# A causal mask as a GpSimd select on the probabilities in place of a TensorE product

## The chip, the core and the metric
The kernel runs on one core of a Trainium2 chip. The time is the device time of one execution in microseconds (us). A profiled execution gives the trace; its span runs from the first instruction to the last, and all moments below are counted from its start.

## What is computed
One decoder layer on x of 16 sequences (tiles) of 128 rows by 128 features, in this order: an attention block of three parts (a minimal gated recurrent unit, causal attention with 16 heads of 8 features, a gated feed-forward part, each behind an RMS norm and with a residual), a layernorm; a cross-attention to a context, a layernorm; a mixture of 8 experts of which each row uses 2, a layernorm. The part that matters here:

```python
scores = jnp.einsum('bhcqd,bhckd->bhcqk', qc, kk) / np.sqrt(Wd_)
mask = (kidx <= W + j) & (kidx >= j + 1) & ((kidx >= W) | (cidx > 0))
scores = jnp.where(mask[None, None], scores, jnp.finfo(scores.dtype).min)
attn = jax.nn.softmax(scores, axis=-1)
out = jnp.einsum('bhcqk,bhckd->bhcqd', attn, vv)
```

With 128 rows per sequence and a window of 128 this is plain causal attention within a tile: query q sees keys 0 to q.

## The kernel before
Each tile k of 128 rows goes through a long chain of pieces on five engines. The program is a loop over steps t, written out for each engine by hand: `run(t, lag, piece)` lets an engine do a piece for tile t - lag, so that one step holds pieces of about a dozen tiles. `pair` and `slow` do the same for pieces that run for two tiles in a step or pause in some steps, `once` for pieces of the setup. The order of the lines in an engine's `step` is the order of its queue, and an engine never overtakes: an instruction that waits holds all that stand behind it. Order between engines comes from semaphores alone; `after(engine, name, n)` makes an engine wait until semaphore `name` has counted to n.

The scores are made twice for each tile, in quarters of four heads, from bf16 parts of q and k that stand in stacks of 125 or 128 rows.

- First pass (`scores`, lines 616 to 628): queries on the partitions. VectorE takes each row's maximum (`maxima`, line 1129), GpSimd splits the negated maxima into three bf16 parts (`max_split`, lines 477 to 483, for the next tile than the one whose second pass is running), TensorE transposes them (`max_turn`, line 633), ScalarE copies them out, and a DMA puts them into the stack of q (`max_stack`).
- Second pass (`scores_turned`, lines 636 to 645): keys on the partitions, the maximum already subtracted through the stack's extra rows. Four matmuls fill one PSUM bank, one for each head of the quarter. ScalarE exponentiates the bank into `probs` (`exponentials`, line 915), 128 keys x 4 heads x 128 queries in f32 for each quarter, and the values products (`att_values`, line 655) multiply it with v.

The causal mask lies in two places. For queries 0 to 52 (MROWS is 53) it is in the stacks: 53 rows of their contraction hold the mask. For queries 53 to 127 the second pass adds a fifth matmul, the identity times the constant tile `below`, which holds -1e30 where the key lies after the query (line 645). In the first pass `above` does the same (line 628). Both tiles are made once by GpSimd (`causal_tiles`, lines 429 and 431), and the first scores wait for both (semaphore `causal`).

The quarters of one tile in TensorE's queue: quarters 0, 1 and 2 of the second pass stand in one step, then the values products of quarters 0 and 1, `max_turn` a few entries later, quarter 3 in the beginning of the next step, and after it the values products of quarters 2 and 3. The values products of quarter n wait for `att_p`, ScalarE's count of exponentials. ScalarE's exponentials of quarter n wait for the second pass's quarter n and for the values products of the tile before to have read that part of `probs`.

GpSimd's queue in a step, in order: the sum of expert terms (lines 492 and 495), a GRU decay (462), the powers for norms (437 and 439: a small multiply-add and a power, each time), a residual (472), the low part of q and k for the tile three ahead (`qk_low`, 488), the split of the maxima (477 to 483), a residual (467), powers, a GRU decay, powers. The layernorm powers are read by VectorE (line 1100), the others by ScalarE's normalizations.

Of the kernel before, what the change touches and what calls it, by code (L numbers as in the profile page):

```python
# [26 lines left out]
P = 128  # L27
# [8 lines left out]
MROWS = SROWS - QROWS  # L36
REPLICA_DMAS = 2 * 16 * PARTS
QUARTER = HEADS // 4
RING = 3
# [4 lines left out]
MASKED = -1e30  # L44
# [47 lines left out]
gru_ss gru_rs gru_xn gru_xT_ps gru_xT gru_gates_ps gru_tanh gru_xs gru_decay gru_scan gru_hT_ps gru_x1  # L92
qkv_ss qkv_rs qkv_xn qkv_xT_ps qkv_xT qkv_ps qkv_hi qkv_rest qkv_mid qkv_lo
max_scores_ps max_max max_parts max_mT_ps max_mT max_v_ps max_v
att_scores_ps att_p att_vT_ps att_vT att_o_ps att_rd att_o att_oT_ps att_oT att_y_ps att_x2
ffn_ss ffn_rs ffn_xn ffn_xT_ps ffn_xT ffn_gate_ps ffn_up_ps ffn_tanh ffn_t1 ffn_h ffn_x02 ffn_y_ps ffn_z
ffn_stats ffn_mv ffn_rs1 ffn_y1 ctx_T_ps ctx_T ctx_kv_ps ctx_kv
xat_xT_ps xat_xT xat_s_ps xat_sm xat_p xat_pT_ps xat_pT xat_rd xat_y1b xat_y_ps xat_z
# [9 lines left out]
def decoder_layer(nc, x, ctx, mask, w_mix, Wg, bg, Wv, bv, Wd, bd, w_attn, Wqkv, Wo, w_ffn, Wgate, Wup,  # L108
# [5 lines left out]
    with ExitStack() as stack:  # L114
        def sb(name, shape, dt=F32):
            return stack.enter_context(nc.sbuf_tensor(name, shape, dt))
# [24 lines left out]
        ident = sb("ident", [P, P])  # L141
        identb = sb("identb", [P, P], BF16)
        above = sb("above", [P, 4, P], BF16)
        below = sb("below", [P, 4, P], BF16)
        rows_q = sb("rows_q", [P, P], BF16)
        rows_k = sb("rows_k", [P, P], BF16)
        flat = sb("flat", [P, 2, P], BF16)
# [103 lines left out]
        def run(t, lag, piece, *more):  # L251

            k = t - lag
            if 0 <= k < TILES:
                piece(k, k % 2, *more)
# [145 lines left out]
        def _(pool):  # L401
# [23 lines left out]
            def causal_tiles():  # L425

                pool.wait_ge(S["const_pool"], 6)
                zeros = flat[:, 0:1, :].to_broadcast([P, 4, P])
                nc.gpsimd.affine_select(out=above[:], in_=zeros, compare_op=ALU.is_ge, fill=MASKED, base=0,
                                        pattern=[[0, 4], [-1, P]], channel_multiplier=1).then_inc(S["causal"], 1)  # L430
                nc.gpsimd.affine_select(out=below[:], in_=zeros, compare_op=ALU.is_ge, fill=MASKED, base=0,
                                        pattern=[[0, 4], [1, P]], channel_multiplier=-1).then_inc(S["causal"], 1)

            def power(src, dst, ready, k, rsd, scale, eps, tmp, used):

# [38 lines left out]
            def max_split(k, b):  # L474
# [7 lines left out]
                after(pool, "max_parts", 4 * k + 3)  # L482
                nc.gpsimd.tensor_tensor(nm_parts[:, b, 2, :], nm_rest[:, b, :], nm_parts[:, b, 1, :], ALU.subtract).then_inc(S["max_parts"], 1)

            def qk_low(k, b):
                after(pool, "qkv_mid", k + 1)
                after(pool, "parts_saved", 32 * (k - 1))
                nc.gpsimd.tensor_tensor(qk_parts[:, b, :, 2, :], qk_rest[:, b, :, :], qk_parts[:, b, :, 1, :], ALU.subtract).then_inc(S["qkv_lo"], 1)
# [8 lines left out]
            def step(t):  # L497
                run(t, 12, moe_add)
                pair(t, 2, 1, gru_decay)
                pair(t, 0, 0, gru_power)  # L500
                run(t, 8, ffn_power)
                run(t, 10, xat_residual)
                run(t, 3, qk_low)
                run(t, 5, max_split)
                run(t, 8, ffn_residual)
                run(t, 9, ffn_ln_power)
                run(t, 2, qkv_power)
                pair(t, 1, 0, gru_decay)
                run(t, 10, xat_ln_power)
                once(t, 0, row_patterns)  # L510
                pair(t, 0, 1, gru_power)
                once(t, 2, causal_tiles)
                run(t, 12, moe_ln_power)
# [4 lines left out]
        def _(pe):  # L518
# [97 lines left out]
            def scores(k, b, n):  # L616

                if k == 0 and n == 0:
                    pe.wait_ge(S["const_pool"], 4)
                    pe.wait_ge(S["causal"], 2)  # L620
                    pe.wait_ge(S["w_m0"], 1)
                if n == 0:
                    pe.wait_ge(S["stacked_%d" % (k % RING)], REPLICA_DMAS * (k // RING + 1))
                after(pe, "max_max", 4 * k + n)
                for h in range(QUARTER):
                    nc.tensor.matmul(ps_scores[:, h, :], q_stack[0:SROWS, k % RING, QUARTER * n + h, :],  # L626
                                     k_stack[0:SROWS, k % RING, QUARTER * n + h, :], start=(h == 0), stop=False)
                nc.tensor.matmul(ps_scores[:, :, MROWS + 1:P], identb[:], above[:, :, MROWS + 1:P], start=False, stop=True).then_inc(S["max_scores_ps"], 1)  # L628
# [7 lines left out]
            def scores_turned(k, b, n):  # L636
                if k == 0 and n == 0:
                    pe.wait_ge(S["w_m1"], 1)
                if n == 0:
                    pe.wait_ge(S["m_stacked_%d" % (k % RING)], 16 * (k // RING + 1))  # L640
                after(pe, "att_p", 4 * k + n)
                for j in range(QUARTER):
                    h = EIGHTS * (n // 2) + 2 * j + n % 2
                    nc.tensor.matmul(ps_probs[:, j, :], k_stack[:, k % RING, h, :], q_stack[:, k % RING, h, :], start=(j == 0), stop=False)  # L644
                nc.tensor.matmul(ps_probs[:, :, MROWS:P], identb[:], below[:, :, MROWS:P], start=False, stop=True).then_inc(S["att_scores_ps"], 1)  # L645

            def att_values(k, b, n):

                if n == 0:
                    after(pe, "max_v", k + 1)  # L650
                    bank_free(pe, k, "att_values")
                after(pe, "att_p", 4 * k + n + 1)
                r, t = n // 2, n % 2
                for j in range(QUARTER):
                    last = nc.tensor.matmul(view("att_values")[COLS * j:COLS * j + COLS, r, :], values[:, b, t, QUARTER * r + j, :],  # L655
# [691 lines left out]
```

## Time and profile before

| what | value |
|---|---|
| median of 3 runs | 254.05 us (253.26 to 254.32) |
| span of the profiled execution | 250.6 us |
| busy: TensorE, weight load | 223.3 us (89%), 181.3 us (72%) |
| busy: VectorE, ScalarE, GpSimd | 190.1 (76%), 175.9 (70%), 137.7 us (55%) |
| mask products of the second pass | 64, 293 ns each in the groups, 18.7 us |
| the four score matmuls of each quarter | 256, 219 ns each, 24.7 us |
| chain that ended last, shares | TensorE 75%, VectorE 7%, DMA 5% |

The busy time of TensorE counts each matmul from its start to its modelled end, and matmuls overlap. So its sum says that work was there, and what an instruction holds is read from the starts of its neighbours. The time of an execution is a few us above its span: it starts before the first instruction and ends after the last. A number such as 254.05 is the median of executions without a profile; the span is that of one execution with it.

### The profile page before, as it was taken

Reading aid. Unit: us, or ns where it says so; the run is one execution under the profiler, and the core shown is the slowest. Engines: PE = TensorE matmul, PEld = TensorE weight load, DVE = VectorE, ACT = ScalarE, POOL = GpSimd, SP = SyncE. Lnnn points to the kernel's source line nnn. Section 1 sums busy time; section 2 is a strip of 40 time slices with the busy share of each in tenths; the row PEclk is TensorE's granted clock in tenths of the full one; section 3 lists DMA queues with packets and bytes.
Section 4 is the critical chain, followed back from the end, with each engine's and each line's share of the span. In section 5 each row is a group of like instructions: output and inputs, shape, how many; then the busy total and the mean of one; then the engine's idle time right before and its main releaser. Section 6 shows DMA issues by size and latency. Waiting matters only on the chain.

```text
span 250.6 us, 7859 instructions
## 1 busy us (share of the span) xinstructions
PE 223.3 (89%) x2222; PEld 181.3 (72%) x2222; DVE 190.1 (76%) x695; ACT 175.9 (70%) x662; POOL 137.7 (55%) x367
## 2 busy tenths in 40 slices
PE   1887988999999999999999999999999999886640
PEld 1675877888889997878887887878887887663310
DVE  2266485576577577889898989898898978999864
ACT  4478998999867777686867778776756777653440
POOL 4356665554351825575664757575555546564542
PEclk9999999999999999999999999999999999999995
DMA  4793556533543233252323233342500000000000
GB/s 102 204 291 77 140 135 145 135 86 100 118 107 99 45 97 96 47 131 48 103 63 99 58 96 85 78 113 51 130 16 2 16 10 5 10 12 13 10 10 22
DMA packets 33707, 20.11 MB, mean 80 GB/s; under 512 B 20481, under 2 KB 31233, under 8 KB 33665
## 3 DMA queue, kind: packets, MB, share of 16 engines
q1 hardware_dynamic: 33232, 19.48, 31.3%
q8 instruction: 19, 0.31, 0.5%
q14 instruction: 24, 0.19, 0.3%
q10 hardware_dynamic: 432, 0.13, 0.2%
HBM read 14.16 MB, written 5.24 MB: 77 GB/s over the span
## 4 chain that ended last, share of the span: by engine, by line
PE 75%; DVE 7%; DMA 5%; SPq 4%; issue 4%; POOL 2%; ACT 1%; POOLq 0%; DVEq 0%; ACTq 0%
PE ps L688 11%; PE ps L756 8%; PE ps L655 7%; PE ps L577 7%; PE ps L703 6%; PE ps_probs L644 6%; PE ps_scores L626 6%; PE ps_probs L645 3%; PE ps_scores L628 3%; PE ps L606 3%; SPq L294 3%; PE ps L729 3%; PE ps L589 2%; DMA xbv_sb<-in_L_xattn_bv_dram 2%; DMA k_stack<-qk_scratch 1%
## 5 line engine op out<-in xcount | busy, mean ns | idle before, releaser
L1129 DVE TENSOR_REDUCE neg_max<-ps_scores 128x4 f32<-128x512 f32 x64 | 44.0, 688 | 18.0 <-PE ps_scores L628 17.4
L915 ACT ACTIVATE probs<-ps_probs 128x512 f32<-128x512 f32 x64 | 38.7, 605 | 2.8 <-PE ps_probs L645 2.3
L437 POOL TENSOR_SCALAR ms<-ss 128x1 f32<-128x1 f32 x48 | 10.5, 220 | 49.6 <-ACT junk L840 47.7
L756 PE MATMUL ps<-w_moe,y2T 128*128 128x512 f32 x64 | 32.9, 599 | 2.1 <-DVE z L1196 1.4
L688 PE MATMUL ps<-xT,guT 128*128 128x128 f32 x256 | 33.9, 276 | 0.4 <-ACT xT L939 0.4
L688 PEld LDWEIGHTS ps<-xT,guT 128*128 128x128 f32 x256 | 31.6, 192 | 0.8 <-ACT xT L939 0.8
L439 POOL TENSOR_TENSOR rs<-ms,neghalf 128x1 f32<-128x1 f32 x48 | 27.2, 568 | 4.0
L439 POOL TENSOR_TENSOR lrs<-ve,neghalf 128x1 f32<-128x1 f32 x48 | 26.3, 548 | 4.0
L626 PE MATMUL ps_scores<-k_stack,q_stack 125*128 125x128 bf16 x256 | 24.9, 219 | 0.8 <-DVE neg_max L1129 0.3
L644 PE MATMUL ps_probs<-q_stack,k_stack 128*128 128x128 bf16 x256 | 24.7, 219 | 0.3 <-DMA q_stack<-nmT 0.3
L437 POOL TENSOR_SCALAR ve<-mv 128x1 f32<-128x1 f32 x48 | 9.2, 191 | 26.9 <-DVE mv L1206 11.0
L644 PEld LDWEIGHTS ps_probs<-q_stack,k_stack 128*128 128x128 bf16 x256 | 19.7, 101 | 4.2 <-issue 3.4
L626 PEld LDWEIGHTS ps_scores<-k_stack,q_stack 125*128 125x128 bf16 x256 | 19.9, 100 | 2.9 <-DVE neg_max L1129 1.0
L655 PE MATMUL ps<-probs,values 128*32 128x128 f32 x512 | 20.6, 279 | 0.0
L996 ACT ACTIVATE terms<-ps,moe_c 128x128 f32<-128x128 f32 x64 | 18.3, 374 | 2.9 <-PE ps L756 1.5
L844 ACT ACTIVATE xn<-x_all,rs 128x128 f32<-128x128 f32 x48 | 19.0, 408 | 1.6 <-POOL rs L439 1.4
L645 PE MATMUL ps_probs<-below,identb 128*128 128x300 bf16 x64 | 18.7, 293 | 0.0
L628 PE MATMUL ps_scores<-above,identb 128*128 128x296 bf16 x64 | 18.7, 292 | 0.0
L589 PE MATMUL ps<-xT,gruT 128*128 128x128 f32 x96 | 16.1, 312 | 1.8 <-ACT xT L862 1.3
L703 PE MATMUL ps<-outT,hidden 128*128 128x128 f32 x128 | 17.1, 276 | 0.4 <-DVE hidden L1157 0.4
L589 PEld LDWEIGHTS ps<-xT,gruT 128*128 128x128 f32 x96 | 14.3, 222 | 3.2 <-ACT xT L862 2.2
L703 PEld LDWEIGHTS ps<-outT,hidden 128*128 128x128 f32 x128 | 15.7, 192 | 0.9 <-DVE hidden L1157 0.8
(157 smaller groups left out, 617.0 us busy)
## 6 DMA issues: line engine op xcount, KB each, us to landing
q_stack<-qk_scratch SPq DMA_DIRECT2D x48, 96.0 KB
k_stack<-qk_scratch SPq DMA_DIRECT2D x48, 96.0 KB
qk_scratch<-qk_parts SPq DMA_DIRECT2D x16, 192.0 KB, 2.3
ctx_sb<-in_ctx_dram SPq DMA_DIRECT2D x4, 256.0 KB, 3.6
qk_scratch<-qk_parts SPq DMA_DIRECT2D x16, 64.0 KB, 2.2
out_dram<-x_all SPq DMA_DIRECT2D x16, 64.0 KB, 1.6
x_all<-in_x_dram SPq DMA_DIRECT2D x1, 640.0 KB, 8.5
raw<-in_L_ffn_Wi_dram SPq DMA_DIRECT2D x1, 512.0 KB, 7.0
```

Source lines behind the costliest of these rows:

```text
L439: nc.gpsimd.tensor_tensor(dst, tmp, neghalf[:], ALU.pow).then_inc(S[rsd], 1)
L589: last = nc.tensor.matmul(view("gru_gates")[:, n, :], gruT[:, n, :], xT[:, 0, b, :], start=True, stop=True)
L626: nc.tensor.matmul(ps_scores[:, h, :], q_stack[0:SROWS, k % RING, QUARTER * n + h, :], k_stack[0:SROWS, k % RING, QUARTER * n + h, :], sta ...
L628: nc.tensor.matmul(ps_scores[:, :, MROWS + 1:P], identb[:], above[:, :, MROWS + 1:P], start=False, stop=True).then_inc(S["max_scores_ps"], 1)
L644: nc.tensor.matmul(ps_probs[:, j, :], k_stack[:, k % RING, h, :], q_stack[:, k % RING, h, :], start=(j == 0), stop=False)
L645: nc.tensor.matmul(ps_probs[:, :, MROWS:P], identb[:], below[:, :, MROWS:P], start=False, stop=True).then_inc(S["att_scores_ps"], 1)
L655: last = nc.tensor.matmul(view("att_values")[COLS * j:COLS * j + COLS, r, :], values[:, b, t, QUARTER * r + j, :], probs[:, n, j, :], star ...
L688: last = nc.tensor.matmul(view(fill)[:, n, :], guT[:, g, n * P:(n + 1) * P], xT[:, 1, b, :], start=True, stop=True)
L703: last = nc.tensor.matmul(view("ffn_down")[:, 0, :], hidden[:, b, n, :], outT[:, n, :], start=(n == 0), stop=(n == FF - 1))
L756: nc.tensor.matmul(as_one(view(fill)), y2T[:, b, :], w_moe[:, 4 * n:4 * n + 4, :], start=True, stop=True).then_inc(S[("moe_m0_ps", "moe_m1 ...
L915: nc.scalar.activation(probs[:, n, :, :], ps_probs[:], ACT.Exp, scale=HD ** -0.5).then_inc(S["att_p"], 1)
L1129: nc.vector.tensor_reduce(neg_max[:, b, QUARTER * n:QUARTER * n + QUARTER], ps_scores[:], AX_X, ALU.max, negate=True).then_inc(S["max_max" ...
```

## The change
The mask product of the second pass and its constant `below` go. The four score matmuls of a quarter become separate (each starts and ends its own accumulation). GpSimd gets a new piece, `keep_causal`, twice for each tile: it sets to zero, in place in `probs`, what lies after the query, for queries 53 to 127 of two quarters at once (128 partitions x 8 heads x 75 queries, f32). Its first call waits for the exponentials of quarters 0 and 1 and stands between `qk_low` and `max_split`; its second waits for those of quarters 2 and 3 and stands behind the power of the q, k and v norm (`qkv_power`). The values products wait for the new semaphore `att_kept`, quarters 0 and 1 for the first call, 2 and 3 for the second.

```diff
-                nc.gpsimd.affine_select(out=below[:], in_=zeros, compare_op=ALU.is_ge, fill=MASKED, base=0,
-                                        pattern=[[0, 4], [1, P]], channel_multiplier=-1).then_inc(S["causal"], 1)
...
+            def keep_causal(k, b, g):
+
+                after(pool, "att_p", 4 * k + 2 * g + 2)
+                later = probs[:, 2 * g:2 * g + 2, :, MROWS:P].rearrange("p n j q -> p (n j) q")
+                nc.gpsimd.affine_select(out=later, in_=later, compare_op=ALU.is_ge, fill=0.0, base=MROWS,
+                                        pattern=[[0, 2 * QUARTER], [1, P - MROWS]], channel_multiplier=-1).then_inc(S["att_kept"], 1)
...
                 run(t, 3, qk_low)
+                run(t, 6, keep_causal, 0)
                 run(t, 5, max_split)
                 run(t, 8, ffn_residual)
                 run(t, 9, ffn_ln_power)
                 run(t, 2, qkv_power)
+                run(t, 6, keep_causal, 1)
                 pair(t, 1, 0, gru_decay)
...
-                    pe.wait_ge(S["causal"], 2)
+                    pe.wait_ge(S["causal"], 1)
...
-                    nc.tensor.matmul(ps_probs[:, j, :], k_stack[:, k % RING, h, :], q_stack[:, k % RING, h, :], start=(j == 0), stop=False)
-                nc.tensor.matmul(ps_probs[:, :, MROWS:P], identb[:], below[:, :, MROWS:P], start=False, stop=True).then_inc(S["att_scores_ps"], 1)
+                    last = nc.tensor.matmul(ps_probs[:, j, :], k_stack[:, k % RING, h, :], q_stack[:, k % RING, h, :], start=True, stop=True)
+                last.then_inc(S["att_scores_ps"], 1)
...
-                after(pe, "att_p", 4 * k + n + 1)
+                after(pe, "att_kept", 2 * k + n // 2 + 1)
```

## Rows read from the trace of the kernel before

**Rows 1.** Stretches: us, busy (instructions) by engine, TensorE's granted clock, DMA share, GB/s
```profile
112.40:123.80 11.40, 11.40 (x127) 9.29 (x125) 10.10 (x39) 8.53 (x33) 7.26 (x20) 1.00 0.27 65
230.00:250.00 20.00, 7.57 (x23) 3.10 (x22) 13.71 (x63) 5.85 (x24) 8.67 (x20) 0.83 0.05 14
```

**Rows 2.** Chain that ended last, 18 to 50 us: start, us, what
```profile
40.91 0.14 issue
...
43.14 0.13 PE ps_probs L645
```

**Rows 3.** TensorE's groups: form, count, busy us, mean ns, idle before
```profile
L645 PE MATMUL ps_probs<-below,identb 128*128 128x300 bf16 x64 | 18.7, 293 | 0.0
```

**Rows 4.** Timeline of GpSimd in the setup: start, us, instruction, idle before it
```profile
19.05 0.64 POOL L429 TENSOR_SCALAR_AFFINE_SELECT above<-flat 128x512 bf16<-128x512 bf16 x1
19.64 0.64 POOL L431 TENSOR_SCALAR_AFFINE_SELECT below<-flat 128x512 bf16<-128x512 bf16 x1
...
21.94 0.67 POOL L488 TENSOR_TENSOR qk_parts<-qk_rest,qk_parts 128x256 bf16<-128x256 f32 x1 [0.38 <-ACT qk_parts L896]
```

**Rows 5.** GpSimd's groups by form
```profile
L492 POOL TENSOR_TENSOR term_pairs<-terms 128x256 f32<-128x256 f32 x16 | 11.6, 725 | 7.1 <-ACT terms L996 7.1
...
L467 POOL TENSOR_TENSOR x<-x_all 128x128 f32<-128x128 f32 x16 | 7.3, 455 | 0.0
...
L405 POOL TENSOR_SCALAR_AFFINE_SELECT ident<-ident 128x128 f32<-128x128 f32 x1 | 0.3, 292 | 0.2 <-POOL ident L403 0.2
```

**Rows 6.** Timeline of one full step, all engines
```profile
119.99 0.60 ACT L915 ACTIVATE probs<-ps_probs 128x512 f32<-128x512 f32 x1
...
122.32 0.64 PE L655 MATMUL ps<-probs,values 128*32 128x128 f32 x16
...
124.46 0.69 DVE L1129 TENSOR_REDUCE neg_max<-ps_scores 128x4 f32<-128x512 f32 x1 [0.74 <-PE ps_scores L628]
...
126.55 0.19 POOL L437 TENSOR_SCALAR ms<-ss 128x1 f32<-128x1 f32 x1 [2.06 <-ACT junk L840]
...
127.69 0.60 ACT L915 ACTIVATE probs<-ps_probs 128x512 f32<-128x512 f32 x1
127.87 0.67 POOL L488 TENSOR_TENSOR qk_parts<-qk_rest,qk_parts 128x256 bf16<-128x256 f32 x1
...
128.64 0.20 POOL L477 CAST nm_parts<-neg_max 128x16 bf16<-128x16 f32 x1
...
129.30 0.64 PE L655 MATMUL ps<-probs,values 128*32 128x128 f32 x16
...
129.47 0.22 POOL L483 TENSOR_TENSOR nm_parts<-nm_rest,nm_parts 128x16 bf16<-128x16 f32 x1
...
130.13 0.24 PE L633 MATMUL ps<-identb,nm_parts 128*48 128x128 bf16 x1
```

**Rows 7.** Timeline of the first step with a second pass, all engines
```profile
43.41 0.28 DVE L1106 SCALAR_TENSOR_TENSOR gru_xs<-gru_t 128x128 f32<-128x128 f32 x1
...
44.01 0.67 POOL L488 TENSOR_TENSOR qk_parts<-qk_rest,qk_parts 128x256 bf16<-128x256 f32 x1 [0.33 <-ACT qk_parts L896]
...
44.27 0.56 DVE L1106 SCALAR_TENSOR_TENSOR gru_xs<-gru_t 128x128 f32<-128x128 f32 x1
...
44.62 0.26 POOL L477 CAST nm_parts<-neg_max 128x16 bf16<-128x16 f32 x1
...
45.13 0.64 PE L655 MATMUL ps<-probs,values 128*32 128x128 f32 x16
...
45.52 0.22 POOL L483 TENSOR_TENSOR nm_parts<-nm_rest,nm_parts 128x16 bf16<-128x16 f32 x1
...
46.07 0.24 PE L633 MATMUL ps<-identb,nm_parts 128*48 128x128 bf16 x1
...
47.26 0.60 ACT L915 ACTIVATE probs<-ps_probs 128x512 f32<-128x512 f32 x1
...
48.18 0.64 PE L655 MATMUL ps<-probs,values 128*32 128x128 f32 x16
```

More of the change, by code:

```diff
@@ L94 @@
 max_scores_ps max_max max_parts max_mT_ps max_mT max_v_ps max_v
-att_scores_ps att_p att_vT_ps att_vT att_o_ps att_rd att_o att_oT_ps att_oT att_y_ps att_x2
+att_scores_ps att_p att_kept att_vT_ps att_vT att_o_ps att_rd att_o att_oT_ps att_oT att_y_ps att_x2
 ffn_ss ffn_rs ffn_xn ffn_xT_ps ffn_xT ffn_gate_ps ffn_up_ps ffn_tanh ffn_t1 ffn_h ffn_x02 ffn_y_ps ffn_z
@@ L143, in decoder_layer @@
         above = sb("above", [P, 4, P], BF16)
-        below = sb("below", [P, 4, P], BF16)
         rows_q = sb("rows_q", [P, P], BF16)
```

## Prediction
> **What bounds the kernel now.** I read the stretches first, then the chain of waits, then one step of the loop instruction by instruction. In a step of the full loop TensorE is busy 11.40 of 11.40 us at a granted clock of 1.00, with VectorE at 10.10, ScalarE at 8.53 and GpSimd at 7.26 [rows 1]. So in the attention steps TensorE's own queue sets the pace, and an instruction taken out of it is worth the time until the next one can start, as long as nothing else becomes late. Only the tail is different: from 230 us on TensorE works 7.57 of 20 us, at 0.83 [rows 1]; no mask lies there. I call the step in which tile k goes through the first three quarters of the second score pass "step k"; there are sixteen, from 41 to 209 us, and steps 6 to 12 are alike, 11.38 us each.
>
> **What is removed.** On the chain one mask product holds TensorE for 0.13 us before the next instruction takes over [rows 2]. Its 293 ns in the groups [rows 3] are the pipelined latency, of which the next matmul covers the rest. 64 products by 0.13 are 8.3 us, or 0.52 per step. The flags of the score matmuls cost nothing: the same 256 instructions remain. The second setup select goes too, 0.64 us at 19.64; two entries later GpSimd idles 0.38 us until ScalarE's middle part of q and k, before 21.94 [rows 4], so I take 0 for it, between -0.64 and 0.
>
> **What a select costs.** No row has this select: 128 x 600 f32, in place. A 128-element f32 select takes 292 ns [rows 5] and a 512-element bf16 one 0.64 us [rows 4]. The slope is (640 - 292) / 384 = 0.91 ns per element, so 600 elements are 292 + 472 x 0.91 = 0.72 us. The lower end is the 0.59 us between the starts of the two setup selects [rows 4]. The upper end goes by the two-input slope: 128 elements 0.455, 256 elements 0.725 [rows 5], 2.1 ns each, so 0.455 + 472 x 2.1 ns = 1.45 us. I take 0.72: of the three it is the one read from rows of the operation itself.
>
> **Where the 32 selects lie.** Each GpSimd queue entry waits for the one before. The first select of a step (I call it keep 0) stands behind the low part of q and k (line 488) and ahead of the split of the maxima (lines 477 to 483), whose result TensorE transposes at line 633. The values products of quarters 0 and 1 (line 655) now wait for it and no longer for the exponentials alone. The second one, keep 1, stands behind a power and ahead of the GRU decay and the layernorm powers.
>
> In step 8 [rows 6] line 488 runs 127.87 to 128.54. The next entry starts 0.06 before the end of the one before where it has nothing to wait for (44.62 after 44.01 + 0.67 [rows 7]); exponential 1 is done at 128.29. So keep 0 runs 128.48 to 129.20. A release reaches TensorE's matmul 0.14 later [rows 2]: 129.34. TensorE would be there at 129.30 less two removed products: the start of this GpSimd run is set by TensorE's q and k projection, through ScalarE's squares (126.55 [rows 6]), and two removed products (0.25 to 0.26) lie between. That is 129.05, so it waits 0.29. The split then starts at 129.14 where it now starts at 128.64, takes 1.05 as now (128.64 to 129.69), ends at 130.19, and reaches TensorE at 130.33. Line 633 would be ready at 130.13 + 0.04 = 130.17, so another 0.16 goes. Keep 1: exponential 3 ends at 120.59, the values products of quarters 2 and 3 start at 122.32 [rows 6]; 0.05 + 0.72 + 0.14 fit in, no cost. Waits of 0.45 to 0.46 against 0.52 saved: the step gains 0.06. Seven such steps: -0.4 us.
>
> Step 0 is tighter [rows 7]. Keep 0 runs 44.62 to 45.34 and releases at 45.48; TensorE would be at 45.13 - 0.25 = 44.88: 0.60. The split, 1.12 long here, ends at 46.34 and releases at 46.48 against 46.07 + 0.35: 0.06. TensorE stands 0.41 late, less one removed product 0.28. Exponential 3 ends at 47.86 + 0.28; keep 1 and the release take 0.91, so 49.05 against 48.18 + 0.28: 0.59. Together 1.25 against 0.52: +0.73. The same rows of steps 1 to 5, read in the same way, give +0.44, +0.11, -0.20, -0.22 and -0.38, as each step grows and TensorE comes later to these products. Steps 13 to 15 have no line 488 (its tile is three ahead), keep 0 takes its place, and the whole 0.52 is saved: -1.56.
>
> **Behind the waiting instruction.** In steps 6 to 12 everything on GpSimd behind keep 0 comes 0.5 to 0.6 us later, and VectorE's layernorm applies with it; VectorE has 0.74 us of waiting for TensorE's scores in the step [rows 6], which takes that in. The GRU entries behind keep 1 in steps 0 to 3 come up to 1.5 us later; the scans that read them run several us after, so 0.
>
> VectorE instructions with two SBUF operands run long beside a large GpSimd one: line 1106 takes 0.28 us at 43.41 and 0.56 at 44.27, beside line 488 [rows 7]. A select next to line 488 holds it, or is held, longer; in steps 0 to 2 TensorE is late by more than that anyway, in step 3 I count 0.2 us. In steps 6 to 12 keep 1 can meet VectorE's add at line 1261, inside the 0.74.
> The Trainium skill, "SBUF — State Buffer", section on the two separate sides of SBUF, says why: GpSimd and such a VectorE instruction share a pair of ports as an exclusive lock, and the one that comes second stands still for the whole instruction. By the rows of line 1106 the trace agrees (0.28 against 0.56). By that rule every select that meets such an instruction costs one of the two engines up to the other's whole length; the sum above has it at 0.2, and the slower rival below is where it would decide.
>
> **Sum.** 0.73 + 0.44 + 0.11 - 0.20 - 0.22 - 0.38 - 0.4 - 1.56 + 0.2 = -1.3 us. The profiled execution spans 250.6 us; the median of the runs is 254.05, 3.5 above, which I take to stay. So the span becomes 249.3 and the time 252.7 us. Of 8.3 us saved, 7.0 return as waits for GpSimd.
>
> **Rivals.**
> (a) The whole saving arrives: 254.05 - 8.3 = 245.7. For it: GpSimd is busy 7.26 of 11.40 us. Against it: its free time (2.06 us before 126.55 [rows 6]) lies ahead of the run that matters, not in it. Halves of this, if the release is quicker or the select nearer 0.59 (13 steps x 0.13 = 1.7 less, so 251.0), reach down to 249.
> (b) Slower: the select is longer than I take, by its eight short rows per partition or by the port it shares with VectorE. Each 0.1 us more delays both TensorE waits in steps 0 to 12 by 0.1, and keep 1 in steps 0 and 1, so about 1.5 us in all. The run breaks even at 0.81 us and is slower by over 0.5% from about 0.89. At 1.0 us the time is 252.7 + 2.8 x 1.5 = 256.9; at the upper end of 1.45, 263. For it: GpSimd runs without a gap through this stretch [rows 6], so nothing swallows it. Against it: the same instruction's own rows.
> (c) No change: the waits eat everything, select between 0.79 and 0.88: 253.8 to 255.2. The per-step balance of -0.06 is the difference of two numbers eight times as large, so this lies close.
>
> **How the numbers follow.** Forecast 0.45 (own range 251.3 to 253.7; two thirds of it below 252.8), rival (a) with its halves 0.15, (c) 0.14, (b) 0.26. About 0.5%, 1.27 us, is what a measurement of this kernel can tell from no change. Faster is then 0.30 + 0.15 = 0.45, same 0.15 + 0.14 = 0.29, slower 0.26. The range leaves out the lower half of (a) and the upper half of (b): 249.5 to 257.5.
>
> **What would show it.** Right: in the groups the mask product of line 645 is gone, GpSimd has 32 selects of about 0.72 us in their place; TensorE shows waits ended by GpSimd, about 0.3 us at the first values products and 0.16 at the transpose of the maxima in a full step, and over 0.5 us at both values products in the first two steps; a full step lasts 11.3 us, the last three 0.5 less than now. Wrong: a select of over 0.8 us; TensorE with no wait on GpSimd and steps of 10.9; a wait in a place that I gave none, above all at VectorE's results after the layernorms; VectorE instructions with two SBUF operands at 0.6 us or more in every full step.

## The result: slower by 0.8%

The changed kernel takes 255.76 us (median of 7 runs, 254.02 to 256.37) against 254.05 us (7 runs). The ratio is 1.0076, 95% interval 1.0052 to 1.0100: slower, by less than one per cent but clearly. The forecast was 252.7 us, faster; the time lies inside the range of 249.5 to 257.5, which is wide, and on the other side of no change.

The profiled execution spans 251.8 us (its own time 254.02, so 2.2 us lie around the span). Runs differ in the setup, so I count from the first matmul of the second score pass of tile 0 to the end: 209.52 us before, 211.48 after, +1.96 or 0.77% of 254.05, which agrees with the ratio. Line numbers of after from the select on differ from those before: the second-pass matmuls are line 650 (644), the values products 661 (655), the transpose of the maxima 639 (633), the split 474 to 480 (477 to 483), `qk_low` 492 (488), the feed-forward residual 464 (467), the layernorm applies 1106 (1100), the v projection 620 (614), the sum of the experts 1267 (1261), the gate 1157 (1151).

The table has the length of each step, from the start of quarter 0 of one tile's second pass to that of the next, read from the timelines. Steps 6 to 11 are a mean; "rest" runs from the start of step 15 to the end of the span.

| us | 0 | 1 | 2 | 3 | 4 | 5 | 6-11 | 12 | 13 | 14 | rest |
|---|---|---|---|---|---|---|---|---|---|---|---|
| before | 8.20 | 8.93 | 9.92 | 10.47 | 10.70 | 11.52 | 11.38 | 11.27 | 10.82 | 9.89 | 49.51 |
| after | 9.19 | 9.79 | 10.24 | 10.75 | 10.71 | 11.27 | 11.53 | 11.15 | 10.37 | 9.44 | 49.38 |
| e1, no mask | 8.12 | 8.91 | 9.67 | 10.00 | 10.24 | 11.06 | 10.93 | 10.83 | 10.38 | 9.44 | 49.24 |
| e5, residual later | 9.06 | 9.80 | 10.24 | 10.44 | 10.57 | 11.26 | 11.26 | 11.15 | 10.37 | 9.44 | 49.87 |
| e6, values filled | 9.74 | 10.72 | 10.24 | 11.06 | 10.61 | 11.30 | 11.12 | 10.93 | 10.41 | 9.38 | 49.64 |
| e8, short select | 8.10 | 8.95 | 9.79 | 10.22 | 10.23 | 11.07 | 10.93 | 10.82 | 10.38 | 9.44 | 49.23 |
| e9, second only | 8.68 | 9.25 | 9.88 | 10.26 | 10.49 | 11.32 | 11.22 | 11.07 | 10.62 | 9.69 | 50.12 |
| e10, mixed | 8.20 | 8.93 | 9.87 | 10.27 | 10.48 | 11.32 | 11.22 | 11.07 | 10.37 | 9.44 | 50.06 |

The change costs about 2.2 us in steps 0 to 5, 0.15 in each full step, and gives 0.45 in each of steps 13 and 14. The rest of e9 and e10 is 0.6 us longer than in before: from 24 to 40 us into it the granted clock is 0.92 and 0.87 in e9, 0.93 and 0.86 in e10, by stretches of 8 us, where before and after have 1.00. Mask work ends within the first 8 us of the rest, so the steps are the better measure of these two.

### The profile page after: what moved, and what is told of

Read it like the earlier page. It is cut to its first block, busy times and chain, and to the rows that moved or that the text cites. A ratio compares the mean times of both kernels' runs of the same rounds, so it can differ in the third digit from the quotient of the medians.

```text
span 251.8 us, 7761 instructions
## 1 busy us (share of the span) xinstructions
PE 220.4 (88%) x2158; PEld 176.5 (70%) x2158; DVE 193.3 (77%) x695; ACT 176.3 (70%) x662; POOL 161.1 (64%) x398
## 4 chain that ended last, share of the span: by engine, by line
PE 51%; POOL 16%; issue 10%; DVE 8%; ACT 5%; DMA 4%; SPq 4%; POOLq 0%; DVEq 0%; ACTq 0%
PE ps L694 11%; PE ps L661 7%; PE ps L762 6%; PE ps L583 5%; POOL probs L486 5%; PE ps_scores L632 4%; PE ps_probs L650 3%; SPq L293 3%; PE ps L709 3%; PE ps L735 3%; POOL qk_parts L492 2%; PE ps L612 2%; ACT junk L846 2%; POOL rs L436 2%; PE ps_scores L634 2%
## 5 line engine op out<-in xcount | busy, mean ns | idle before, releaser
L762 PE MATMUL ps<-w_moe,y2T 128*128 128x512 f32 x64 | 33.7, 611 | 2.1 <-DVE z L1202 1.4
L694 PE MATMUL ps<-xT,guT 128*128 128x128 f32 x256 | 34.7, 278 | 0.6 <-ACT xT L945 0.4
L486 POOL TENSOR_SCALAR_AFFINE_SELECT probs<-probs 128x600 f32<-128x600 f32 x32 | 24.7, 773 | 5.9 <-ACT probs L921 5.9
L632 PEld LDWEIGHTS ps_scores<-k_stack,q_stack 125*128 125x128 bf16 x256 | 18.7, 99 | 2.3 <-DVE neg_max L1135 1.0
L661 PEld LDWEIGHTS ps<-probs,values 128*32 128x32 f32 x512 | 12.4, 109 | 9.9 <-issue 7.7
L1106 DVE TENSOR_SCALAR y<-z,mv,lrs 128x128 f32<-128x128 f32 x32 | 12.4, 387 | 6.8 <-POOL lrs L436 6.8
```

The costliest lines, as they stand in the source:

```text
L486: nc.gpsimd.affine_select(out=later, in_=later, compare_op=ALU.is_ge, fill=0.0, base=MROWS, pattern=[[0, 2 * QUARTER], [1, P - MROWS]], ch ...
L694: last = nc.tensor.matmul(view(fill)[:, n, :], guT[:, g, n * P:(n + 1) * P], xT[:, 1, b, :], start=True, stop=True)
L762: nc.tensor.matmul(as_one(view(fill)), y2T[:, b, :], w_moe[:, 4 * n:4 * n + 4, :], start=True, stop=True).then_inc(S[("moe_m0_ps", "moe_m1 ...
```

## The profile after

The chain that ended last, share of the span by engine, from the page of after:

```profile
PE 51%; POOL 16%; issue 10%; DVE 8%; ACT 5%; DMA 4%; SPq 4%; POOLq 0%; DVEq 0%; ACTq 0%
```

TensorE had 75% of it before. GpSimd now carries 16%: it ends waits of TensorE that did not exist. Step 8, the stretch that answers to the first line of [rows 1] (same columns):

```profile
125.37:136.90 11.53, 11.30 (x121) 9.03 (x120) 10.26 (x41) 8.68 (x32) 8.59 (x22) 1.00 0.36 88
```

TensorE is no longer busy throughout (11.30 of 11.53 us), at the same granted clock of 1.00. The groups of after (form, count, busy us, mean ns, idle before and its releaser):

```profile
L486 POOL TENSOR_SCALAR_AFFINE_SELECT probs<-probs 128x600 f32<-128x600 f32 x32 | 24.7, 773 | 5.9 <-ACT probs L921 5.9
L661 PE MATMUL ps<-probs,values 128*32 128x128 f32 x512 | 20.6, 278 | 4.8 <-POOL probs L486 4.5
L1106 DVE TENSOR_SCALAR y<-z,mv,lrs 128x128 f32<-128x128 f32 x32 | 12.4, 387 | 6.8 <-POOL lrs L436 6.8
```

The group of [rows 3] is gone. The select takes 773 ns against the 0.72 us estimated from [rows 4, 5]. Values products wait 4.5 us for it. And a layernorm apply of VectorE (y, line 1106) waits 6.8 us for its power on GpSimd. Now step 8 instruction by instruction, which answers to [rows 6]:

```profile
start us, us, engine line op out<-in xcount [idle before <-releaser]
...
130.07 0.76 POOL L486 TENSOR_SCALAR_AFFINE_SELECT probs<-probs 128x600 f32<-128x600 f32 x1
...
130.98 0.65 PE L661 MATMUL ps<-probs,values 128*32 128x128 f32 x16 [0.17 <-POOL probs L486]
...
131.81 0.46 POOL L464 TENSOR_TENSOR x<-x_all 128x128 f32<-128x128 f32 x1
131.90 0.10 PEld L639 LDWEIGHTS ps<-identb,nm_parts 128*48 128x48 bf16 x1 [0.21 <-POOL nm_parts L480]
...
132.62 0.55 POOL L436 TENSOR_TENSOR lrs<-ve,neghalf 128x1 f32<-128x1 f32 x1
...
133.31 0.35 DVE L1106 TENSOR_SCALAR y<-z,mv,lrs 128x128 f32<-128x128 f32 x1 [0.56 <-POOL lrs L436]
...
134.04 0.76 POOL L486 TENSOR_SCALAR_AFFINE_SELECT probs<-probs 128x600 f32<-128x600 f32 x1
134.26 0.67 DVE L1267 TENSOR_TENSOR z<-acc 128x128 f32<-128x128 f32 x1
...
135.40 0.65 PE L661 MATMUL ps<-probs,values 128*32 128x128 f32 x16
135.68 0.68 DVE L1157 SCALAR_TENSOR_TENSOR gate<-gate_t,ps 128x512 f32<-128x512 f32 x1
...
136.47 0.30 PEld L620 LDWEIGHTS ps<-qkvT,qkv_xT 128*128 128x128 f32 x2 [0.20 <-issue]
```

The same instructions in step 8 of before:

```profile
131.14 0.34 DVE L1100 TENSOR_SCALAR y<-z,mv,lrs 128x128 f32<-128x128 f32 x1
...
132.09 0.26 DVE L1261 TENSOR_TENSOR z<-acc 128x128 f32<-128x128 f32 x1
...
133.09 0.68 DVE L1151 SCALAR_TENSOR_TENSOR gate<-gate_t,ps 128x512 f32<-128x512 f32 x1
...
133.70 0.64 PE L655 MATMUL ps<-probs,values 128*32 128x128 f32 x16
...
134.49 0.30 PEld L614 LDWEIGHTS ps<-qkvT,qkv_xT 128*128 128x128 f32 x2
```

Two TensorE waits on GpSimd are there where they were forecast: 0.17 at the values products (forecast 0.29) and 0.21 at the transpose of the maxima (0.16). The rest is VectorE. Its apply y waits 0.56 us for a power that stands behind keep 0 on GpSimd (0.22 in every other step, where y is as late). Its sum z then meets keep 1 and takes 0.67 us instead of 0.26. Both make the gate late: it ended 0.07 us after the second values products started (133.77 against 133.70) and now ends 0.96 after (136.36 against 135.40). The v projection uses the PSUM bank that the gate reads, and in before its weight load starts 0.79 us after those values products (134.49 - 133.70). So the gate had 0.72 us to spare and now has none: the weight load starts 0.11 after the gate's end and 1.07 after the values products, after 0.20 us of idle time. That the gate is what ends this wait the row does not say ("issue"); it is read from the moments here and tested below.

The late power does not do it by itself. In step 12 of after y waits as long, but the sum z meets only the end of keep 1 (0.31 us):

```profile
179.43 0.35 DVE L1106 TENSOR_SCALAR y<-z,mv,lrs 128x128 f32<-128x128 f32 x1 [0.56 <-POOL lrs L436]
...
180.39 0.31 DVE L1267 TENSOR_TENSOR z<-acc 128x128 f32<-128x128 f32 x1
...
181.44 0.68 DVE L1157 SCALAR_TENSOR_TENSOR gate<-gate_t,ps 128x512 f32<-128x512 f32 x1
...
181.52 0.64 PE L661 MATMUL ps<-probs,values 128*32 128x128 f32 x16
...
182.31 0.30 PEld L620 LDWEIGHTS ps<-qkvT,qkv_xT 128*128 128x128 f32 x2
```

The load is 0.79 after the values products again, as in before, without a wait.

In step 0 the waits at the values products are 0.70 (forecast 0.60) and 0.44 us (0.59), and the one at the transpose of the maxima is 0.26 (0.06); these rows answer to [rows 7]:

```profile
43.93 0.81 POOL L486 TENSOR_SCALAR_AFFINE_SELECT probs<-probs 128x600 f32<-128x600 f32 x1
44.05 0.96 DVE L1118 TENSOR_TENSOR_SCAN gru_h<-gru_a,gru_xs 128x128 f32<-128x128 f32 x1
...
44.89 0.65 PE L661 MATMUL ps<-probs,values 128*32 128x128 f32 x16 [0.70 <-POOL probs L486]
...
45.92 0.10 PEld L639 LDWEIGHTS ps<-identb,nm_parts 128*48 128x48 bf16 x1 [0.26 <-POOL nm_parts L480]
...
48.47 0.64 PE L661 MATMUL ps<-probs,values 128*32 128x128 f32 x16 [0.44 <-POOL probs L486]
```

## Experiments

The theory after reading both traces: in full steps a select costs twice, once as a wait of TensorE for GpSimd (forecast), and once because what stands behind it on GpSimd makes VectorE late, which returns to TensorE through a PSUM bank (not forecast). Rivals: the products were worth less than 8.3 us; the two visible waits alone, that is the select's length, are all; the detour over a third engine costs by itself, whatever the length. The ratios below are to the kernel before, on the same chip; a diff is against the changed kernel, or against the experiment that its first sentence names.

**e1, no mask on either engine.** Quarters carry no mask for queries 53 to 127 in the second pass; neither product nor select is there.

```diff
-                run(t, 6, keep_causal, 0)
...
-                run(t, 6, keep_causal, 1)
...
-                after(pe, "att_kept", 2 * k + n // 2 + 1)
+                after(pe, "att_p", 4 * k + n + 1)
```

> Leaves out the second pass's causal mask for queries 53 to 127: neither the product nor the selects, the values products wait for the exponentials as before. My theory (the product's 0.13 us is worth its whole time on TensorE, and the selects give it back as waits): all 8.3 us arrive, 245.8 us against 254.05 before, a full step of 10.86 us. Rival A (the product was hidden anyway, or four separate accumulations cost TensorE what the product took): within 1.3 us of the kernel before, a full step of 11.4.

Measured 247.4 us, ratio 0.9757 (0.9716 to 0.9797). A full step is 10.93 us, 0.455 less than before, so a product is worth 0.114 us there and not 0.13. Steps 0, 1 and 2 give only 0.08, 0.02 and 0.25 of the 0.52 credited to each. The saving to be had is 2.43% of 254.05 = 6.2 us, not 8.3. What keeps the first steps from giving more shows in its stretches of steps 0 and 1:

```profile
42.55:50.67 8.12, 7.97 (x104) 6.85 (x102) 5.43 (x12) 8.06 (x33) 4.34 (x14) 1.00 0.60 130
50.67:59.58 8.91, 8.72 (x109) 7.50 (x107) 5.62 (x14) 8.61 (x34) 4.51 (x14) 1.00 0.44 116
```

ScalarE is busy 8.06 of 8.12 and 8.61 of 8.91 us (in before 7.85 of 8.20 and 8.65 of 8.93): it stands right behind TensorE and seems to take over as soon as TensorE has less to do. That is read from busy times; no run here gives ScalarE less work to test it.

In its step 8 the gate ends 0.44 after the second values products, where it was 0.07 in before:

```profile
131.86 0.68 DVE L1155 SCALAR_TENSOR_TENSOR gate<-gate_t,ps 128x512 f32<-128x512 f32 x1
132.10 0.64 PE L659 MATMUL ps<-probs,values 128*32 128x128 f32 x16
132.90 0.30 PEld L618 LDWEIGHTS ps<-qkvT,qkv_xT 128*128 128x128 f32 x2
```

So taking the products out already halves the gate's time to spare, from 0.72 to 0.36 us, since TensorE then comes earlier and VectorE does not.

**e2, the v projection behind quarter 0** on TensorE, so that the gate has more time.

```diff
-                run(t, 5, v_project)
                 run(t, 3, qkv_turn)
                 run(t, 6, scores_turned, 0)
+                run(t, 5, v_project)
```

> The changed kernel with one move in TensorE's queue: the v projection stands behind quarter 0 of the second pass. My theory: of the 0.15 us that a full step lost, 0.20 is a wait that I had not seen: the selects make VectorE late (0.56 us waiting for a layernorm power, 0.41 us more on its add of the expert sums, which meets the second select), VectorE frees the PSUM bank of the gate late, and the v projection waits for that bank. The move gives 0.33 us more time, so the full step falls from 11.53 to 11.33 and the time by 1.4 to 2 us, to 254. Rival B (only the select's length at the two places behind it counts, 0.76 in place of 0.72 us): no change, 255.8, full step 11.53.

Measured 258.78 us, ratio 1.0209 (1.0168 to 1.0250), a full step of 11.75: a miss. From the waits of the whole run (us, times, longest):

```profile
PE ps L583 <- ACT terms L1002: 1.5, 6, 0.3
```

The next instruction, the transpose for q, k and v, takes a bank whose reader (the expert terms on ScalarE) is late too, and the v projection no longer fills that wait. So the lateness reaches TensorE at more than one bank; moving one user does not help. It does not separate the theories.

**e3, values 0 and 1 a step later**, beside values 2 and 3, with keep 0 behind the layernorm power, to take the first wait away altogether.

```diff
-                run(t, 6, keep_causal, 0)
                 run(t, 5, max_split)
                 run(t, 8, ffn_residual)
                 run(t, 9, ffn_ln_power)
+                run(t, 6, keep_causal, 0)
...
+                run(t, 7, att_values, 0)
+                run(t, 7, att_values, 1)
                 run(t, 7, att_values, 2)
...
-                run(t, 6, att_values, 0)
-                run(t, 6, att_values, 1)
```

> The changed kernel with the values products of quarters 0 and 1 moved to the next step, ahead of those of quarters 2 and 3, and the first select moved behind the layernorm power on GpSimd. My theory: no wait for a select is left, VectorE's layernorm is not late; TensorE comes 0.57 us earlier to the transpose of the maxima and now waits there for 0.6 us. Full step 11.3 to 11.4, time 253 to 254.5. Rival B: the wait for the first select is gone, nothing else changes: full step 11.53 less 0.3, so 11.23 and less, time 252.

Measured 254.09 us, ratio 1.0022 (0.9997 to 1.0047). The waits between 100 and 172 us:

```profile
PEld ps L639 <- POOL nm_parts L480: 4.1, 6, 0.7
```

The wait at the values products is gone, and the one at the transpose of the maxima is 0.7 a step (0.21 in after): TensorE arrives there earlier, by the values products that no longer stand ahead of it. A full step is 11.30.

**e4, e3 with the transpose of the maxima last in the step.**

```diff
-                run(t, 5, max_turn)
...
-                run(t, 7, att_turn)
                 run(t, 4, scores, 0)
+                run(t, 7, att_turn)
+                run(t, 5, max_turn)
```

> As e3_values_later, and at the end of TensorE's step the order is scores of quarter 0, transpose of the attention output, transpose of the maxima (it was: transpose of the maxima, of the output, scores). My theory: the wait for the maxima is filled by 0.5 us of other work; 0.1 us of waiting is left in a step, full step 10.9 us, the first steps lose nothing to selects: 246.5 to 248 us, below the kernel before. Rival A (the product was hidden): no gain over the kernel before, 254.

Measured 256.15 us, ratio 1.0109 (1.0069 to 1.0148), a full step of 11.31: a miss. The waits between 100 and 172 us have moved again:

```profile
PEld ps L583 <- DVE y L1106: 3.3, 7, 0.6
...
PEld ps L583 <- DVE att_o L1146: 1.8, 6, 0.4
```

With GpSimd's waits out of the way, TensorE waits for VectorE. In these steps y waits at most 0.2 us for its power and z takes 0.25, so in this order VectorE looks late without the selects' doing.

**e5, the feed-forward residual behind keep 1** on GpSimd, everything else as in after. GpSimd's run up to the maxima stays as it is; only the powers that VectorE waits for, and keep 1 behind them, come some 0.4 us earlier.

```diff
-                run(t, 8, ffn_residual)
                 run(t, 9, ffn_ln_power)
                 run(t, 2, qkv_power)
                 run(t, 6, keep_causal, 1)
+                run(t, 8, ffn_residual)
```

> The changed kernel with one move on GpSimd: the residual of line 464 (0.46 us) stands behind the second select, so the layernorm power that VectorE waits for comes 0.46 us earlier. TensorE's queue and both selects stay where they are. My theory (a late VectorE hands banks over late to TensorE near the v projection): VectorE's wait of 0.56 us for the power nearly goes, TensorE's wait at the v projection (0.20) goes or halves, full step 11.53 to 11.35, time 1 to 1.5 us under the changed kernel's 255.8. Rival B (only the length of the select at the two places behind it counts): full step stays 11.53, time 255.8.

Measured 254.09 us, ratio 1.0028 (1.0000 to 1.0055), a full step of 11.26, 0.27 less than after. Its step 8:

```profile
131.07 0.64 PE L661 MATMUL ps<-probs,values 128*32 128x128 f32 x16 [0.17 <-POOL probs L486]
131.99 0.10 PEld L639 LDWEIGHTS ps<-identb,nm_parts 128*48 128x48 bf16 x1 [0.21 <-POOL nm_parts L480]
...
132.98 0.35 DVE L1106 TENSOR_SCALAR y<-z,mv,lrs 128x128 f32<-128x128 f32 x1 [0.15 <-POOL lrs L436]
...
133.93 0.72 DVE L1267 TENSOR_TENSOR z<-acc 128x128 f32<-128x128 f32 x1
...
135.40 0.68 DVE L1157 SCALAR_TENSOR_TENSOR gate<-gate_t,ps 128x512 f32<-128x512 f32 x1
...
136.28 0.30 PEld L620 LDWEIGHTS ps<-qkvT,qkv_xT 128*128 128x128 f32 x2
```

The waits for GpSimd are the same to the hundredth, VectorE's wait for the power is 0.15 instead of 0.56, the gate ends 0.20 before the v projection's load, and the idle 0.20 there is gone. That the waits on GpSimd alone make the full step falls; the late VectorE is shown. The sum z still meets the select (0.72), so an earlier power takes the stall away just as the missing meeting does in step 12 of after. Of the 0.61 us by which the full step of after is longer than e1's, the stall is 0.27 by this difference, and the 0.34 that e5 keeps are the two waits for GpSimd. Behind the steps e5 loses 0.5 us ("rest").

**e6, e5 with work put into the two waits**: `scores` 0 of the next tile ahead of values 0 and 1.

```diff
-                run(t, 6, att_values, 0)
-                run(t, 6, att_values, 1)
...
                 run(t, 8, ffn_turn)
+                run(t, 4, scores, 0)
+                run(t, 6, att_values, 0)
+                run(t, 6, att_values, 1)
                 run(t, 5, max_turn)
...
-                run(t, 4, scores, 0)
```

> As e5_residual_later, and on TensorE the scores of quarter 0 of the next tile (0.36 us) stand ahead of the values products of quarters 0 and 1 and no longer behind the transpose of the maxima. My theory: TensorE fills the wait for the first select and comes to the transpose of the maxima when it is ready; full step 10.95 to 11.1, time 249 to 250.5, below the kernel before; the first steps still wait for the second select (0.6 and 0.4 us). Rival C (each move only brings the next late producer to light, as in e3 and e4): full step 11.3, time 253 to 254.

Measured 256.33 us, ratio 1.0112 (1.0073 to 1.0151): a miss. The full step is 11.12, 0.19 over e1's; the stall at the v projection is back in it, for in step 8 the load (139.98) starts 0.11 after the gate's end (139.87) and 1.01 after the second values products (138.97). Steps 0, 1 and 3 are longer than in after. In step 0:

```profile
46.83 0.81 POOL L486 TENSOR_SCALAR_AFFINE_SELECT probs<-probs 128x600 f32<-128x600 f32 x1
46.94 0.96 DVE L1118 TENSOR_TENSOR_SCAN gru_h<-gru_a,gru_xs 128x128 f32<-128x128 f32 x1
...
48.23 0.30 PE L583 MATMUL ps<-ident,gru_h 128*128 128x128 f32 x1 [1.10 <-DVE x_all L1122]
...
48.94 0.64 PE L661 MATMUL ps<-probs,values 128*32 128x128 f32 x16
```

The values products now stand behind a transpose of the recurrent unit, which waits for VectorE's work behind a scan that takes 0.96 us beside the select (0.41 alone).

**e7, e6 with values 2 and 3 moved behind `xat_scores` and `gru_turn`.**

```diff
-                run(t, 7, att_values, 2)
-                run(t, 7, att_values, 3)
                 once(t, 4, expert_weights, 0)
                 run(t, 10, xat_scores)
                 pair(t, 1, 0, gru_turn)
+                run(t, 7, att_values, 2)
+                run(t, 7, att_values, 3)
```

> As e6_values_filled, and the values products of quarters 2 and 3 stand behind the cross-attention scores and the turn of the GRU input (0.3 to 0.5 us later). My theory: the waits for the second select in the first two steps shrink by 0.3 to 0.5 each; full step as in e6 or 0.1 longer, since the cross-attention scores now come early to their ScalarE copy; time 0.5 us under e6. Rival C: slower than e6 by over 0.5 us through that copy.

Measured 257.54 us, ratio 1.0194 (1.0146 to 1.0241), a full step of 11.11: nothing more in the full steps, and steps 3 and 4 grow to 11.78 and 11.32. A miss.

**e8, a short select**: 8 of the 75 queries, so the mask is left out for the other 67. Waits and order as in after.

```diff
-                later = probs[:, 2 * g:2 * g + 2, :, MROWS:P].rearrange("p n j q -> p (n j) q")
+                later = probs[:, 2 * g:2 * g + 2, :, MROWS:MROWS + 8].rearrange("p n j q -> p (n j) q")
```

> The changed kernel with each select over 8 queries (64 elements for each partition) in place of 75, so the mask of the second pass stays open for queries 61 to 127; all waits and places stay. My theory: the length does it. A select of 0.23 us leaves no wait at the transpose of the maxima, 0 to 0.1 at the first values products, VectorE is not late: full step 10.9 to 11.0 and 248 to 249 us, near the kernel without any mask (247.4). Rival D (the way over GpSimd itself, in-order waiting and two more releases, costs the time, whatever the length): full step 11.3 or more, 253 us or more.

Measured 247.92 us, ratio 0.9786 (0.9747 to 0.9824); a full step is 10.93, as in e1. One select of step 8:

```profile
125.96 0.31 POOL L486 TENSOR_SCALAR_AFFINE_SELECT probs<-probs 128x64 f32<-128x64 f32 x1
```

The detour over GpSimd is free in a full step. Every cost there comes from the 0.46 us by which the whole select is longer (0.76 against 0.30), and 0.46 us is more than the run of GpSimd has to give. The short select leaves z at 0.26 too, so this run takes the delay and the meeting away together.

**e9, half of the change**: the select for quarters 2 and 3 (keep 1), the product for 0 and 1.

```diff
+def selects(k, g):
+    return g == 1
...
             def keep_causal(k, b, g):
+                if not selects(k, g):
+                    return
...
+                if not sel:
+                    last = nc.tensor.matmul(ps_probs[:, :, MROWS:P], identb[:], below[:, :, MROWS:P], start=False, stop=True)
```

> Half of the change: quarters 2 and 3 of every tile are masked by the select (keep 1), quarters 0 and 1 keep the mask product of before. Late-VectorE theory: what costs the change its gain in a full step is keep 0, which stands in GpSimd's gapless run; keep 1 lies in slack (as in rows of step 8, where the values products of quarters 2 and 3 came 0.9 us after it). Two products at 0.114 go and nothing waits: full step 11.38 - 0.23 = 11.15, steps 13 to 15 -0.23 each; step 0 and step 1 wait at their second values products, +0.3 each. Sum +0.6 - 0.5 (steps 2 to 5) - 1.6 (steps 6 to 12) - 0.7 = -2.2, 251.7 us. Rival: any select of 0.76 us costs, because of the VectorE adds it meets (line of the moe sum 0.26 to 0.67); then the full step is 11.4 or more and the time 254 to 255.

Measured 251.4 us, ratio 0.9939 (0.9910 to 0.9969): faster than before. Its step 8 (the sum z is line 1286, the gate 1176, the v projection 632, y 1125):

```profile
131.60 0.35 DVE L1125 TENSOR_SCALAR y<-z,mv,lrs 128x128 f32<-128x128 f32 x1
132.34 0.76 POOL L498 TENSOR_SCALAR_AFFINE_SELECT probs<-probs 128x600 f32<-128x600 f32 x1
132.56 0.67 DVE L1286 TENSOR_TENSOR z<-acc 128x128 f32<-128x128 f32 x1
...
133.97 0.67 DVE L1176 SCALAR_TENSOR_TENSOR gate<-gate_t,ps 128x512 f32<-128x512 f32 x1
134.76 0.30 PEld L632 LDWEIGHTS ps<-qkvT,qkv_xT 128*128 128x128 f32 x2
```

No wait for a power and none for a select. The sum z is stretched as in after (0.67) and a full step is still 0.16 shorter than before. So keep 0 is the half that loses in a full step: with it (after) the step is 0.31 longer. In steps 0 and 1 keep 1 alone loses 0.48 and 0.32.

**e10, mixed**: the select only where the traces showed room, `return g == 1 and k >= 3 or k >= 13` in e9's function.

> The select only where the traces showed room: keep 1 from tile 3 on, keep 0 for tiles 13 to 15 alone (no low part of q and k in their steps); all other quarters keep the mask product. Late-VectorE theory: steps 0 to 2 as before the change, steps 3 to 12 each 0.2 shorter (full step 11.15), steps 13 to 15 each 0.45 shorter: -2.0 - 1.35 = -3.4, 250.5 us, faster than both kernels. Rival (any select costs through the adds it meets): full steps of 11.4 and a gain only in the last three, 252.6 to 254.

Measured 250.98 us, ratio 0.9927 (0.9903 to 0.9950). It beats both kernels: steps 0 to 2 are as before, steps 13 and 14 as after.

**e11, e10 with e5's edit.**

```diff
-                run(t, 8, ffn_residual)
                 run(t, 9, ffn_ln_power)
                 run(t, 2, qkv_power)
                 run(t, 6, keep_causal, 1)
+                run(t, 8, ffn_residual)
```

> The mixed kernel of the run before (select for quarters 2 and 3 from tile 3 on, and for all quarters of tiles 13 to 15), with the residual of the feed-forward input moved behind keep 1 on GpSimd. Late-VectorE theory: in the mixed kernel the full step is 11.22 and not 11.15 because the add of the moe sum still meets keep 1 (0.67 for 0.26 us), so that the gate ends 0.12 before the v projection's weight load starts, as in the changed kernel. With the residual moved VectorE's chain comes up to 0.46 us earlier, the gate ends 0.3 us or more before that load, and the full step is 11.15; 7 x 0.07 = 0.5, so 250.4 us. Rival: the 0.07 is lost elsewhere (a product is worth 0.08 here and not 0.114); then the full step stays 11.2 and the time 251.

Measured 250.89 us, ratio 0.9885 (0.9852 to 0.9918); the full step stays 11.22, and from the first second-pass matmul to the end it is 207.24 us (207.35 in e10), so no difference between the two is shown: a miss. In steps 6, 8 and 10 the gate now ends 0.16 before the load of the v projection, and the step is 11.18. In steps 7, 9 and 11 the load still starts 0.12 after the gate's end, as in step 9:

```profile
144.68 0.65 PE L680 MATMUL ps<-probs,values 128*32 128x128 f32 x16
144.72 0.68 DVE L1176 SCALAR_TENSOR_TENSOR gate<-gate_t,ps 128x512 f32<-128x512 f32 x1
...
145.52 0.30 PEld L632 LDWEIGHTS ps<-qkvT,qkv_xT 128*128 128x128 f32 x2
```

It comes 0.84 us after the second values products here and 0.94 in step 7, not 0.79, and these steps are 11.22 and 11.32. Over the six steps that is 0.04 of the 0.07 us by which two products bring less than 2 x 0.114. Where the other 0.03 goes, which steps 6, 8 and 10 miss too, stays open.

## Why the prediction was wrong

The step that failed is "VectorE has 0.74 us of waiting for TensorE's scores in the step [rows 6], which takes that in". The numbers of a full step, forecast and measured:

| us per full step | forecast | measured |
|---|---|---|
| four products | -0.52 | -0.455 (e1) |
| wait at the values products | 0.29 | 0.17 |
| wait at the transpose of the maxima | 0.16 | 0.21 |
| keep 1's own release | 0 | 0 |
| late VectorE, at the v projection | 0 | 0.20 |
| sum | -0.06 | +0.13, the step itself +0.15 |

The 0.74 us of waiting exist [rows 6], but ahead of a reduction at 124.46. VectorE's results between keep 0 and that point are due earlier: the gate frees a PSUM bank for the v projection, with 0.72 us to spare before and none after. Against the second values products its end came 0.89 us later (from 0.07 to 0.96). Of this 0.37 is TensorE, which comes earlier without the products (e1); 0.1 is y, which is later by that much more than TensorE with its own waits for GpSimd (2.09 us ahead of the second values products in after, 2.19 in e1); and 0.42 is the meeting of z with keep 1, which the prediction saw and put "inside the 0.74". An earlier power (e5) or no meeting (step 12 of after) is enough to take the stall away. Idle time of an engine covers a delay only for what is due behind it. The prediction had listed "a wait in a place that I gave none, above all at VectorE's results after the layernorms" and "VectorE instructions with two SBUF operands at 0.6 us or more in every full step" as what would prove it wrong, and both came.

The second failure is the first stretch. "in the attention steps TensorE's own queue sets the pace, and an instruction taken out of it is worth the time until the next one can start" was said of all sixteen steps from a stretch in the middle [rows 1]. In steps 0 and 1 ScalarE is right behind by its busy times, and e1 gains 0.35 us in steps 0 to 2, not 1.56. That accounts for 1.2 of the 1.5 us by which steps 0 to 5 came out worse than forecast (+2.2 against +0.7). The selects themselves cost 2.5 us over e1 in steps 0 to 2, where the forecast had 2.8 of waits.

Together: steps 0 to 5 +1.5 against the forecast, steps 6 to 12 +1.2 (+0.80 against -0.4), steps 13 to 15 +0.5 (-1.03 against -1.56, in steps 13 and 14 four products at 0.114 each again): 3.2 us, from -1.3 to +1.96.

What held: the place of keep 0 and of both waits; that keep 1 fits in (no wait at the second values products of a full step); waits at both values products of steps 0 and 1, though 0.70 and 0.44, 0.66 and 0.28, where over 0.5 was said of all four; steps 13 to 15 as the ones that gain; the latency of a release (130.83 to 130.98, 0.15). The select was mis-sized a little, 0.75 to 0.88 us (mean 0.773) for 0.72. By rival (b)'s own price that is 0.5 x 1.5 = 0.8 us and not enough to turn the sign; in a full step the two waits came out at 0.38 together, not the forecast 0.45. So rival (b) has the outcome, and with "the port it shares with VectorE" a part of the cause, but its price has no term for the stall. Rival (a) falls with e1: even without any mask 245.7 is not reached. Rival (c) ends at 255.2, under the 255.76. One sum of the prediction has a slip that changes nothing: with a start at 45.28 and 1.12 of length the split of step 0 ends at 46.40, not 46.34, so the wait at the maxima there would be 0.12 and not 0.06; the row has 0.26.

The lock was costed at 0.2 us. By the rows the sum z takes 0.67 instead of 0.26 us beside keep 1 in each of steps 6 to 11, and the scan 0.96 instead of 0.41 in step 0, ending 0.13 and 0.27 us after the select. The Trainium skill, "SBUF — State Buffer", section on the two separate sides of SBUF, has it that the second one stands still until the first is through; these rows agree but for a first part: behind the select's end the sum needs only 0.13 of its own 0.26, the scan 0.27 of its 0.41. By itself the meeting costs a full step little (in e9 the load of the v projection starts 0.84 us after the second values products on the mean of steps 6 to 11, against 0.79); it takes part in the stall when the power is late as well.

## What to carry to other kernels

Before counting idle time as cover, follow each delayed result to its own first reader, the next user of its PSUM buffer among them: slack belongs to a result, not to an engine, and several small delays share it, the earlier arrival of the engine that was relieved among them. Moving work off the bound engine pays only in the stretches where the receiving engine has a gap in front of what others wait for; here the same select gains where it stands in slack (quarters 2 and 3 behind the first tiles, and the last three tiles) and loses elsewhere, and a choice by tile and quarter gave 0.7% where the whole change lost 0.8%. Check the second-busiest engine in each stretch before giving an instruction its full price.

## What the runs showed of the hardware

A GpSimd select of 128 x 600 f32 in place takes 0.76 us undisturbed and one of 128 x 64, in eight rows of eight per partition, 0.30: (0.76 - 0.30) / 536 = 0.86 ns per further element. A 128-element one in a single row takes 0.292 [rows 5]; by that slope 64 elements in one row would take 0.24, so my estimate for eight short rows is some 0.07 us. A VectorE scan of 128 x 128, 0.41 to 0.42 us in all 16 instances of before, takes up to 0.96 beside a select, and the select up to 0.88 itself.
